# A language-model tower of six local-attention layers: from a loop over stages to one unrolled program with each engine's calls in one written order

### What is the reference?

```python
def l2norm(t):
    return t / jnp.maximum(jnp.linalg.norm(t, axis=-1, keepdims=True), 1e-12)

def fp4_quant_dequant(x):                    # first block: its activations and weights
    scale = jnp.maximum(jnp.max(jnp.abs(xb), axis=-1, keepdims=True) / 6.0, 1e-12)
    xn = xb / scale
    return _GRID[jnp.searchsorted(_MID, jnp.abs(xn))] * jnp.sign(xn) * scale

def attn_layer(x, Wqkv, qs, ksc, Wo):        # 16 heads of 64, windows of 64 keys and the 64 before
    q, k, v = heads(split(x @ Wqkv))
    q, k = rotary(l2norm(q) * qs, scale), rotary(l2norm(k) * ksc, 1 / scale)
    return local_attention(q, k, v) @ Wo     # softmax over 128 keys

def ffn_layer(x, g, bln, W1, b1, W2, b2):    # 256 -> 2 x 682 -> 256, padded to 2 x 768
    xn = (x - mu) / jnp.sqrt(var + 1e-05) * g + bln
    a, gate = jnp.split(xn @ W1 + b1, 2, -1)
    return a * gelu(gate) @ W2 + b2

for i in range(6):
    x = attn_layer(shift_tokens(x), ...) + x
    x = ffn_layer(shift_tokens(x), ...) + x
```

### Which lines change?

The two stage functions and their loop are replaced by one program, `tower_layers`, written out for all six layers. It has no stages inside; each engine's calls are listed in one order for a layer, and they wait for one another only by semaphores whose targets count on from layer to layer (`reach`). In attention, pairs 0 to 3 are worked whole and pairs 4 to 7 in two halves of 128 tokens, first half first. The norm and the feed-forward run on halves of 128 tokens (12 chunks in place of 6), on a normalised input, so that 1/deviation is applied before the first product. The products that only keep TensorE busy are gone from the layers, as are the barriers and clears between turns. The result is added and stored by halves. In the first block the quantiser works on signed numbers: the maximum is taken of absolute values, the exponent is masked before rounding, and the block scale is multiplied in at the end, so ScalarE's absolute values and signs and GpSimd's scaling of signs go.

```diff
+def reach(eng, signal, l, n):
+    value = l * signal.per_layer + n
+    if value > 0:
+        eng.wait_ge(signal.sem, value)
+def tower_layers(nc, x, h, out, w_in, w_out, w1, w2, b1, b2, gamma, beta, ident, ones, full, mask, cos, sin, expo,
+                 in_load, out_load, ff_loads, scale_loads, tables):
+    ph = Stage(nc, "lay")
     gw, ni, pairs = HG * HD, HG * HD // P, H // 2
+    WHOLE = 4
+    units = [(p, (0, 1)) for p in range(WHOLE)] + [(p, (t,)) for t in range(QT) for p in range(WHOLE, pairs)]
+    blocks_until = np.cumsum([0] + [2 * len(ts) for _, ts in units]).tolist()
+    CHUNKS = QT * FT
+    HID, LAG = 4, 2
...
+    accs = [acc_ps, proj_ps[:, 1, :]]
+    stats = [proj_ps[:, 0, :], pt_ps]
+    ups = [turn_ps, score_ps[:, 0, :], score_ps[:, 1, :]]
+    downs = [acc_ps, val_ps]
...
+        def mean(l, t):
+            if t == 0:
+                reach(pe, rotated, l, QT * NG)
+            reach(pe, attended, l, KD * (t + 1))
+            for k in range(KD):
+                mm = pe.matmul(stats[t][:, 0:P], ones[:, :], of_half(k, t, True), start=(k == 0), stop=(k == KD - 1))
...
+        def up(l, n):
+            t, m = divmod(n, FT)
+            reach(pe, hid_ready, l, n + 1 - len(ups))
+            if m == 0:
+                reach(pe, normed, l, KD * (t + 1))
+            if n == 0:
+                reach(pe, ff_loaded, l, ff_loaded.per_layer)
+            for part in (1, 0):
+                for k in range(KD):
+                    mm = pe.matmul(ups[n % len(ups)][:, part * P:(part + 1) * P], w1[:, k, part, m * P:(m + 1) * P], xn[:, k, half(t)],
+                                   start=(k == 0), stop=(k == KD - 1))
+            mm.then_inc(up_full.sem, 1)
+        def down(l, n):
+            t, m = divmod(n, FT)
+            reach(pe, hid_ready, l, n + 1)
+            for k in range(KD):
+                mm = pe.matmul(downs[t][:, k * P:(k + 1) * P], w2[:, m, k * P:(k + 1) * P], hid[:, n % HID, :],
+                               start=(m == 0 and k == 0), stop=(m == FT - 1), skip_group_check=True)
...
+        project(0, 0, 0)
+        for l in range(DEPTH):
+            project(l, 1, 0); project(l, 0, 1); project(l, 0, "v"); project(l, 1, "v"); project(l, 2, "v"); turn(l, 0, 0)
+            project(l, 1, 1); turn(l, 0, 1); project(l, 2, 0); scores(l, 0); project(l, 2, 1); turn(l, 1, 0); scores(l, 1)
+            turn(l, 1, 1); project(l, 3, 0); turn_probs(l, 0); scores(l, 2); values(l, 0); project(l, 3, 1); turn(l, 2, 0)
+            turn_probs(l, 1); scores(l, 3); turn(l, 2, 1); values(l, 1); turn_probs(l, 2); project(l, 3, "v"); scores(l, 4)
+            project_out(l, 0, 0); project_out(l, 1, 0); project_out(l, 0, 1); project_out(l, 1, 1); values(l, 2); turn(l, 3, 0)
+            turn_probs(l, 3); project_out(l, 2, 0); scores(l, 5); turn(l, 3, 1); values(l, 3); scores(l, 6); turn_probs(l, 4)
+            project_out(l, 3, 0); scores(l, 7); values(l, 4); turn_probs(l, 5); scores(l, 8); values(l, 5); turn_probs(l, 6)
+            project_out(l, 4, 0); scores(l, 9); values(l, 6); turn_probs(l, 7); project_out(l, 5, 0); project_out(l, 6, 0)
+            values(l, 7); scores(l, 10); turn_probs(l, 8); project_out(l, 7, 0); project_out(l, 2, 1); turn_probs(l, 9)
+            values(l, 8); mean(l, 0); scores(l, 11); project_out(l, 3, 1); values(l, 9); variance(l, 0); turn_probs(l, 10)
+            project_out(l, 4, 1); values(l, 10); turn_probs(l, 11); project_out(l, 5, 1); spread(l, 0); values(l, 11)
+            project_out(l, 6, 1); project_out(l, 7, 1); up(l, 0); mean(l, 1); up(l, 1); up(l, 2); variance(l, 1); up(l, 3); up(l, 4)
+            up(l, 5); spread(l, 1); down(l, 0); down(l, 1); down(l, 2); up(l, 6); down(l, 3); up(l, 7); up(l, 8); down(l, 4)
+            down(l, 5); up(l, 9); up(l, 10); up(l, 11); down(l, 6); down(l, 7); down(l, 8)
+            if l + 1 < DEPTH:
+                project(l + 1, 0, 0)
+            down(l, 9); down(l, 10); down(l, 11)
...
+        def affine(l, t):
+            for k in range(KD):
+                reach(act, scaled, l, KD * t + k + 1)
+                act.activation(xn[:, k, half(t)], xn[:, k, half(t)], ACT.Identity, bias=beta[:, k:k + 1], scale=gamma[:, k:k + 1]).then_inc(normed.sem, 1)
+        def gelu(l, n):
+            reach(act, up_full, l, n + 1)
+            if n >= HID:
+                reach(act, hid_ready, l, n + 1 - HID)
+            m = n % FT
+            act.activation(gate[:, n % HID, :], ups[n % len(ups)][:, P:2 * P], ACT.Gelu, bias=b1[:, FT + m:FT + m + 1]).then_inc(gate_ready.sem, 1)
...
+        def hidden(l, n):
+            reach(dve, gate_ready, l, n + 1)
+            if n >= HID:
+                reach(dve, down_done, l, n + 1 - HID)
+            m = n % FT
+            dve.scalar_tensor_tensor(hid[:, n % HID, :], ups[n % len(ups)][:, 0:P], b1[:, m:m + 1], gate[:, n % HID, :], ALU.add, ALU.mult)\
+                .then_inc(hid_ready.sem, 1)
...
+            sums_of(l, 0, 0); rotate(l, 0, 0); join(l, 0, 0); sums_of(l, 0, 1); rotate(l, 0, 1); join(l, 0, 1); sums_of(l, 1, 0)
+            rotate(l, 1, 0); join(l, 1, 0); rotate(l, 1, 1); sums_of(l, 1, 1); join(l, 1, 1); maxima(l, 0); rotate(l, 2, 0)
+            divide(l, 0); sums_of(l, 2, 0); maxima(l, 1); join(l, 2, 0); rotate(l, 2, 1); sums_of(l, 2, 1); maxima(l, 2)
+            join(l, 2, 1); divide(l, 1); sums_of(l, 3, 0); divide(l, 2); rotate(l, 3, 0); maxima(l, 3); sums_of(l, 3, 1)
+            join(l, 3, 0); rotate(l, 3, 1); join(l, 3, 1); divide(l, 3); maxima(l, 4); maxima(l, 5); divide(l, 4); maxima(l, 6)
+            divide(l, 5); maxima(l, 7); keep_out(l, 4); divide(l, 6); maxima(l, 8); keep_out(l, 5); divide(l, 7); keep_out(l, 6)
+            maxima(l, 9); divide(l, 8); keep_out(l, 7); divide(l, 9); maxima(l, 10); attend(l, 0); keep_out(l, 8); centre(l, 0)
+            maxima(l, 11); divide(l, 10); keep_variance(l, 0); keep_out(l, 9); divide(l, 11); keep_out(l, 10); scale(l, 0)
+            keep_out(l, 11); attend(l, 1); centre(l, 1); hidden(l, 0); hidden(l, 1); hidden(l, 2); keep_variance(l, 1); scale(l, 1)
+            hidden(l, 3); hidden(l, 4); hidden(l, 5); hidden(l, 6); hidden(l, 7); feed(l, 0); hidden(l, 8); hidden(l, 9)
+            hidden(l, 10); hidden(l, 11); feed(l, 1)
...
-        keep_warm(pe, up_ps[:, UPS - 1, 0, 0:S], consts["ones"], tokens(res, 0), 2)
...
-        keep_warm(pe, up_ps[:, 0, 0, 0:P], consts["ones"], consts["full"][:, :], 6)
...
-    def scale(cls, dve, i, mag, scale, inverse):
+    def scale(cls, dve, i, x, scale, inverse):
         if i == 0:
-            return dve.tensor_reduce(scale, cls.blocks(mag), AX.X, ALU.max)
+            return dve.tensor_reduce(scale, cls.blocks(x), AX.X, ALU.max, apply_absolute_value=True)
...
-    def level(cls, dve, i, mag, level, above):
+    def level(cls, dve, i, x, level, above):
         if i == 0:
-            return dve.tensor_scalar(above, mag, 1.0, cls.ROUND, ALU.max, ALU.mult)
+            return dve.tensor_scalar(above.bitcast(I32), x.bitcast(I32), cls.EXPONENT, None, ALU.bitwise_and)
         if i == 1:
-            bits = above.bitcast(I32)
-            return dve.tensor_scalar(bits, bits, cls.EXPONENT, cls.HALF, ALU.bitwise_and, ALU.bitwise_or)
+            return dve.tensor_scalar(above, above, 1.0, cls.ROUND, ALU.max, ALU.mult)
         if i == 2:
-            return dve.tensor_tensor(level, mag, above, ALU.add)
-        return dve.tensor_tensor(mag, level, above, ALU.subtract)
+            return dve.tensor_tensor(level, x, above, ALU.add)
+        return dve.tensor_tensor(x, level, above, ALU.subtract)
...
-    def split(self, act, got):
-        act.wait_ge(*got)
-        for i in range(self.PIECES):
-            cols, _ = self.piece(i)
-            act.activation(self.mag[:, cols], self.raw[:, cols], ACT.Abs).then_inc(self.split_done, 1)
-            act.wait_ge(self.split_done, 2 * i + 1)
-            act.activation(self.raw[:, cols], self.raw[:, cols], ACT.Sign).then_inc(self.split_done, 1)
...
-            Quantiser.times(pool, self.mag[:, cols], self.mag[:, cols], self.inverse[:, blocks]).then_inc(self.scaled, 1)
-            pool.wait_ge(self.split_done, 2 * i + 2)
-            Quantiser.times(pool, self.raw[:, cols], self.raw[:, cols], self.scale[:, blocks]).then_inc(self.scaled, 1)
+            Quantiser.times(pool, self.scaled_raw[:, cols], self.raw[:, cols], self.inverse[:, blocks]).then_inc(self.scaled, 1)
...
-            pool.tensor_tensor(self.raw[:, cols], self.mag[:, cols], self.raw[:, cols], ALU.mult).then_inc(self.quantised, 1)
+            pool.wait_ge(self.scaled, c // self.CHUNKS + 1)
...
-        def split_h(n):
-            act.wait_ge(h_ready, n + 1)
-            wait(act, h_quant, n)
-            act.activation(mag_h[:, :], hid[:, :], ACT.Abs).then_inc(h_abs, 1)
-            act.activation(sign_h[:, :], hid[:, :], ACT.Sign).then_inc(h_sign, 1)
...
-            dve.wait_ge(signs_scaled, call + 1)
-            dve.tensor_tensor(out, mag, sign, ALU.mult).then_inc(done, 1)
```

(91 more changed lines are left out.)

640 lines of the change are left out of this document (279 added, 361 removed).

### What does the profiler show before the change?

The page is one execution under the profiler, slowest core; times in us unless marked ns, Lnnn a source line. Parts: engine busy times, 40 slices in busy tenths (PEclk is TensorE's granted clock), DMA queues, the critical chain, the costliest instruction groups (busy, mean ns, idle before and its releaser), DMA issues. The chain is left out here.

```text
span 737.1 us, 11199 instructions; the slowest of 8 cores (727.2 to 737.1 us)
## 1 busy us (share of the span) xinstructions
PE 648.8 (88%) x3724; PEld 459.6 (62%) x3724; DVE 422.0 (57%) x1298; ACT 327.8 (44%) x938; POOL 185.1 (25%) x213
## 2 busy tenths in 40 slices
PE   6889998987899789889888998878989998899887
PEld 3467777665566555577566755665557756675566
DVE  3239981463355348646763677344864676367735
ACT  1263331431355436733664356513673356435651
POOL 1008220010100044204430254014521443034401
PEclk9995977999999999999999999998999999999999
DMA  7920000000600003410441034110341044103411
GB/s 178 346 87 0 1 1 0 1 1 0 228 1 1 1 20 140 172 65 10 149 171 52 19 123 144 64 64 24 137 172 65 14 145 172 56 18 137 142 50 74
DMA packets 20366, 59.79 MB, mean 81 GB/s; under 512 B 12439, under 2 KB 17055, under 8 KB 17487
## 3 DMA queue, kind: packets, MB, share of 16 engines
q1 hardware_dynamic: 20303, 59.01, 23.1%
HBM read 55.59 MB, written 0.26 MB: 76 GB/s over the span
## 5 line engine op out<-in xcount | busy, mean ns | idle before, releaser
L1045 POOL TENSOR_TENSOR local_rnorm<-local_rnorm,expo 128x8 f32<-128x8 f32 x48 | 80.0, 1667 | 4.0
L937 ACT ACTIVATE local_probs<-local_probs,local_neg_max 128x128 f32<-128x128 f32 x192 | 75.1, 396 | 11.0 <-DVE local_neg_max L987 11.0
L828 PE MATMUL local_proj_ps<-att,xr 128*128 128x512 f32 x144 | 71.6, 628 | 7.2 <-issue 5.7
L987 DVE CUSTOM_DVE_ANT_0 local_probs<-local_score_ps,local_mask,local_rnorm 128x128 f32<-128x128 f32 x192 | 55.6, 344 | 26.8 <-PE local_score_ps L852 26.8
L1111 PE MATMUL ff_up_ps<-ff_xg,w_ff 128*128 128x257 f32 x288 | 68.5, 383 | 0.0
L1111 PEld LDWEIGHTS ff_up_ps<-ff_xg,w_ff 128*128 128x128 f32 x288 | 53.4, 190 | 9.2 <-DVE ff_xg L1186 1.7
L1007 DVE TENSOR_REDUCE local_ssq<-local_sq 128x8 f32<-128x512 f32 x48 | 32.7, 682 | 37.9 <-ACT local_sq L922 37.9
L887 PE MATMUL local_acc_ps<-local_out_t,att 128*128 128x256 f32 x192 | 50.0, 383 | 2.9 <-ACT local_out_t L948 2.9
L922 ACT ACTIVATE local_sq<-local_proj_ps 128x512 f32<-128x512 f32 x36 | 21.5, 598 | 68.7 <-PE local_proj_ps L828 68.7
L1043 POOL TENSOR_SCALAR local_rnorm<-local_ssq 128x8 f32<-128x8 f32 x48 | 11.5, 240 | 154.6 <-DVE local_ssq L1007 154.6
L828 PEld LDWEIGHTS local_proj_ps<-att,xr 128*128 128x128 f32 x144 | 25.7, 195 | 33.4 <-issue 33.4
(11 more groups left out here) (267 smaller groups left out, 1408.2 us busy)
## 6 DMA issues: line engine op xcount, KB each, us to landing
att<-in_w SPq DMA_DIRECT2D x6, 3072.0 KB, 11.5
w_ff<-in_w_ff SPq DMA_DIRECT2D x6, 2304.0 KB, 9.1
att<-in_w SPq DMA_DIRECT2D x6, 1024.0 KB, 8.6
tower_l<-in_l_w SPq DMA_DIRECT2D x1, 4096.0 KB, 28.7
att<-in_w SPq DMA_DIRECT2D x1, 4096.0 KB, 14.5
local_v_shift<-local_v_sb SPq DMA_DIRECT2D x48, 64.0 KB, 2.0
tower_raw<-in_w_quant SPq DMA_DIRECT2D x1, 2240.0 KB, 17.5
tower_spare<-in_l_w SPq DMA_DIRECT2D x1, 2048.0 KB, 10.0
```

Of the source, the lines that this page charges most:

```text
L828: mm = pe.matmul(bank, tokens(x, k, True)[:, part * P:(part + 1) * P], w, start=(k == 0), stop=(k == KD - 1))
L937: act.activation(probs[:, p % PROBS, j, t, :], probs[:, p % PROBS, j, t, :], ACT.Exp, bias=neg_max[:, p % PROBS, j, t:t + 1], scale=-1.0, ...
L987: dve.tensor_tensor_reduce(probs[:, p % PROBS, j, t, :], score_ps[:, j, t * P:(t + 1) * P], mask[:, t, :], rnorm[:, g % 2, t, h:h + 1], 3e ...
L1045: pool.tensor_tensor(rnorm[:, g % 2, t, :], rnorm[:, g % 2, t, :], expo[:, :], ALU.pow).then_inc(rnorm_ready, 1)
```

### How long did it take before?

| | us |
|---|---|
| median of 3 runs | 745.05 (737.55 to 757.31) |
| the profiled execution, its own time | 738.89 |
| its span on the slowest core (7) | 737.1 |
| spans of the 8 cores | 727.2 to 737.1 |
| the residual of attention (L1033) begins first, last (5 layers later) | 318.1, 711.2 |
| the last feed-forward's residual (L1211) ends, the final addition (L1941) begins | 731.9, 734.0 |

### What happened to the run time?

The changed kernel took 687.62 us (median of 4 runs, 686.11 to 706.57), beside 742.22 us for the kernel before in the same set (median of 4, 737.55 to 757.31).

What follows compares the result with a forecast made beforehand. The prediction took the six tower layers, and in them how well TensorE is fed, to bound the kernel. Its terms, 8 + 15 + 24 + 2 + 3 - 5 = 47 us, led from 745 to 698 us, range 674 to 723.

Steps and rivals of the forecast that it cites:

- The turn of the loop: Between layers: TensorE's little work and lowered clock at the loop's turn go when unrolled, a gain of 8 us.
- Holes of TensorE: In the layers: of over 7 us waits a layer, more than half recovered, 4 us a layer, 24 us.
- Warming products: At a layer's head and end: dummy products go, 2.5 us a layer, 15 us if TensorE stays the limit.
- Half-sized work: In feed-forward and attention: twice the feed-forward matmuls at half the columns, more small instructions, a cost of 5 us.
- The end: Behind the last residual: a block boundary goes, a gain of 2 us.
- The quantiser: In the first block: absolute values and GpSimd's sign scaling leave the chain, a gain of 3 us.
- The way to the other side: In the layers: one badly placed call costs 8 us a layer, about 750 us; 0.08 within 2%, 0.04 slower.

### Why was the prediction right, and where its terms were not?

The kernel became faster by a factor of 0.927 (742.2 to 687.6 us) because TensorE, which sets the length of the six layers, lost nearly all its idle time: 7.0 us a layer before, 0.5 us after, with about the same busy time (70.00 of 77 us, then 69.00 of 69.5). A layer went from 76.9 to 69.5 us. The one-program kernel stands against the staged one as follows, per layer, each step measured by a kernel that lacks the next one. Taken in another order the steps could come out otherwise:

- attention as one program with its calls newly ordered, pairs whole, borders to the feed-forward closed: -3.3 us;
- feed-forward in halves on a normalised input, borders closed and filled with dummy products: +2.1 us (22.3 against 20.2);
- the last four head pairs in halves: -2.1 us;
- borders opened, so that the norm of one half and the first feed-forward products run beside the attention of the other half, and the next layer begins beside the last down products: -4.1 us. This is the largest single step, 24 us of the 54.

To this comes the turn of the loop, once: 8.1 us. The Trainium skill ("Perfetto Trace Analysis", section "Optimization Strategy") says that where the most-contended engine changes over time, interleaving the regimes may help in addition to optimizing within each. The trace agrees: in the staged kernel VectorE was busy 7.53 of 8 us and TensorE 7.30 beside early pairs, and in the 20.2 us of a feed-forward VectorE 10.55 us and TensorE 19.38; opening the border was worth more than either step within a stage.

The prediction's sum was 47 us, and 52 (core 4) to 54 us (medians) were measured. That they lie so near is in part luck: the holes gave 15 us more than was counted, and the quantiser and the half-sized work together gave some 5 to 7 us less. Term by term:

**The turn of the loop, 8 us: right.** The step between residuals with the turn in it took 84.96 us where the others took 76.9. What in the turn costs the time was not tried apart.

**Holes of TensorE, 24 us: right in kind, mis-sized.** The prediction counted 7 us of idle time a layer and thought that more than half would be recovered, 4 us. 6.5 were recovered, 39 us in six layers. Its reason was correct, other work between the softmax steps and half a feed-forward beside the rest of attention; the discount for what an order of calls would leave open was too large.

**Warming products, 15 us: only half right.** The prediction counted 2.5 us of dummy work a layer as time that would go, on the condition that TensorE stays the limit. In the staged kernel it is not their cost: with them left out alone the time stayed the same within the interval (ratio 1.0076, 0.9966 to 1.0186), and a layer took 0.9 us more. They filled waits and held the clock: where the clock held, a layer took 76.8 us without them, 0.1 less than with them, and in three of the six layers the feed-forward took 21.9 us in place of 20.2, with the granted clock at 0.82 and 0.75 at the head of one. Only in the one-program kernel is the condition true: the same columns put back there cost 2.25 us a layer, 13.5 us in six. So the term was no gain by itself; it could be had only together with the filled holes.

**Half-sized work, 5 us: right or somewhat small.** The staged kernel without its dummy products was busy 68.06 us in a layer at full clock, and 69.0 were measured after: 0.9 us a layer, 6 us. With the 2.25 us that the dummies cost in the one-program kernel taken from the 69.87 us of a staged layer, it would be 1.4 us a layer, 8 us. Both are estimates from busy times.

**The end, 2 us: right.** From the last residual to the end of core 4 it was 5.2 and is 3.6 us.

**The quantiser, 3 us: this step missed.** The prediction took two absolute values and the sign scaling out of the chain, and they did leave it: from the second hidden product to its quantised form 11.45 us became 8.99. The first block did not get shorter, 256.7 and 257.3 us to the layers' first projection. For the first half of the tokens, the quantised input is ready 1.1 us earlier and TensorE turns it 0.2 us later (134.85 and 135.07 us), as it stands behind the turned weights in TensorE's order. For the second half, gate and up product run 5.00 us before and 6.69 us after on all eight cores, at a granted clock of 1.00 and 0.70 (core 4, 148 to 152 us). On four cores of other kernels with the same first block the product took 5.00 us, and from its start to the last down products it was 17.22 us, against 18.48 before and 18.91 after. So the step itself is worth 1.3 us and not 3: dummy products of TensorE stand in front of the rest of it, until 163.80 us where the quantised form is ready at 162.50. Why the clock falls on most cores was not tried; TensorE's busy time just before was the same in both kernels.

**The way to the other side** (one badly placed call costing 8 us a layer, 750 us) did not come. It was not far-fetched: with only the borders closed, and nothing put in the holes, a layer took 75.2 us, 5.7 more than open.

Before the borders were closed again in the one-program kernel, the expectation that all of the gain lay across them gave 42 to 48 us for it. That was too strong: a core at full clock showed 34 us, of which dummy products in the holes brought 10 back.

### What carries over to other kernels?

The idle time of the bounding engine, stage by stage, is the gain to look for. A stage's own calls, ordered anew and cut finer, recover a part, and running into the neighbouring stage another (here 4.1 us a layer); holding back the output projections alone within the staged attention gave nothing (780.42 us beside 776.66 for the kernel before in the same set), as it only moved the holes. Before counting dummy or redundant work as a gain, look at what waits beside it: work in the shadow of a wait costs nothing until the wait is gone, and then all of it. Price a step on a secondary path by the engine behind it in program order, as the quantiser shows.

### What did the hardware show that was not expected?

**TensorE's clock prices a border twice.** With closed borders, TensorE was busy 1.26 and 1.19 of 2 us between 604 and 608 us, and the granted clock of the next stretches was 0.50 (1.2 GHz of 2.4) and 0.67. With 24 dummy instructions a layer in those holes it stayed 1.00 and a layer became 1.6 us shorter, though TensorE had more to do and its first feed-forward product began no earlier (6.0 us behind the residual in both). The Trainium skill ("TensorE: Matmul & The Clock Gate", section "What's actually happening") says that the default state is throttled and activity releases the throttle. The runs agree: with less for TensorE to do in these 4 us the granted clock fell to 0.50, with the dummies it stayed at 1.00.

**A GpSimd operation stretched a small VectorE one sixfold.** Before, an operation on 128x44 numbers on VectorE took 1.07 us; after, with GpSimd's work gone, it took 0.18 and 0.19 us. It had begun at 144.16 us while GpSimd scaled signs from 143.80 to 145.19 us, and it ended at 145.23 us. The Trainium skill ("SBUF — State Buffer", section "Terms") says that VectorE and GpSimd arbitrate for one pair of ports by an exclusive lock that is held for the full instruction, so the loser is blocked. The end times agree with that. The prediction named the sign scaling in its 3 us for the quantiser without a price of its own; taking it away gave VectorE 0.9 us in each of two calls.
